# Decoder layer, feed-forward stage: scale steps spread over products, gated rows rounded in halves, four integer buffers

### Which function is being tuned?

```python
def activation_quant(x):                      # to 8 bits, per row
    s = 127 / clip(max(abs(x), axis=-1), 1e-5)
    return clip(round(x * s), -128, 127) / s
def bit_linear(x, w):                         # weight_quant: ternary, one scale per matrix
    return activation_quant(x) @ weight_quant(w).T
y = layernorm(x)
h = silu(bit_linear(y, w_gate)) * bit_linear(y, w_up)   # 1024 x 2048
h = ln_weight * h * rsqrt(mean(h * h, axis=-1) + 1e-6)
out = x + bit_linear(h, w_down)               # 1024 x 512
```

### Which lines change?

The second batch's row scales, until now done at step 3, are done in three parts at steps 4, 5 and 6, and the rows' rounding and transposes start one step later. The Newton step of the hidden scales has a step of its own (18), the rest follows at step 19, with the down scale after the inverse scale. Rounding and integers of a tile go in halves of 1024 columns at the steps listed; the integers and their transposes have four buffers each in place of two. All four tiles of batch 0 are rounded before the products end and three are transposed. In the tail, ScalarE empties a tile's bank before it rounds the next tile, and VectorE adds and empties among the second hidden scales.

```diff
-        hq, hT = k.sb("hidden_int", [P, 2, FF], BF16, c), k.sb("hidden_intT", [P, 2, FC, P], BF16, c)
+        hq, hT = k.sb("hidden_int", [P, TB, FF], BF16, c), k.sb("hidden_intT", [P, TB, FC, P], BF16, c)
...
-        HID_ROUND = {20: 0, 23: 1, 26: 2}
-        HID_INT = {22: 0, 25: 1, 28: 2}
-        HID_TR = {25: 0, 28: 1}
+        ROWS_AT = 8
+        HID_ROUND = {21: (0, 0), 22: (0, 1), 23: (1, 0), 24: (1, 1), 26: (2, 0), 27: (2, 1), 29: (3, 0), 30: (3, 1)}
+        HID_INT = {22: (0, 0), 23: (0, 1), 24: (1, 0), 25: (1, 1), 27: (2, 0), 28: (2, 1), 30: (3, 0), 31: (3, 1)}
+        HID_TR = {25: 0, 28: 1, 31: 2}
...
             def transpose_hidden(t):
-                pe.wait_ge(s["h_int"], t + 1)
                 for hf, read in enumerate(("h_eva", "h_evv")):
+                    pe.wait_ge(s["h_int"], 2 * t + hf + 1)
...
-                if 7 <= i < 7 + TB:
-                    transpose_rows(TB + i - 7)
+                if ROWS_AT <= i < ROWS_AT + TB:
+                    transpose_rows(TB + i - ROWS_AT)
                 if i in HID_TR:
                     transpose_hidden(HID_TR[i])
             for t in range(NT):
                 down(t)
-                if t + 2 < NT:
+                if 3 <= t + 2 < NT:
                     transpose_hidden(t + 2)
...
-            def round_hidden(t):
+            def round_hidden(t, hf):
                 act.wait_ge(s["h_inv"], t // TB + 1)
-                round_product(nc, H[:, :, t, :], inv[:, t:t + 1], H[:, :, t, :], k).then_inc(s["round"], 1)
+                half = H[:, 2 * hf:2 * hf + 2, t, :]
+                round_product(nc, half, inv[:, t:t + 1], half, k).then_inc(s["round"], 1)
...
             def evacuate_hidden(t):
                 act.wait_ge(s["h_tr"], 2 * t + 1)
-                if t >= 2:
-                    act.wait_ge(s["down"], t - 1)
+                if t >= TB:
+                    act.wait_ge(s["down"], t - TB + 1)
...
             square(STEPS - 1)
-            for t in range(2, NT):
+            for t in range(3, NT):
+                evacuate_hidden(t)
                 if t + 1 < NT:
-                    round_hidden(t + 1)
-                evacuate_hidden(t)
+                    round_hidden(t + 1, 0)
+                    round_hidden(t + 1, 1)
...
-            def row_scales(b):
+            def row_scales(b, part):
                 tiles = slice(b * TB, b * TB + TB)
                 chain.sync()
-                chain.link(nc.vector.tensor_scalar(xdq[:, tiles], xs[:, tiles], 1e-5, 1.0 / 127.0, ALU.max, ALU.mult))
-                chain.step(nc.vector.tensor_scalar(scg[:, tiles], xdq[:, tiles], wdq[:, 0:1], None, ALU.mult))
-                chain.step(nc.vector.tensor_scalar(scu[:, tiles], xdq[:, tiles], wdq[:, 1:2], None, ALU.mult))
-                chain.link(nc.vector.reciprocal(xs[:, tiles], xdq[:, tiles]))
-                dve.sem_inc(s["y_inv"], 1)
+                if part == 0:
+                    chain.step(nc.vector.tensor_scalar(xdq[:, tiles], xs[:, tiles], 1e-5, 1.0 / 127.0, ALU.max, ALU.mult))
+                elif part == 1:
+                    chain.step(nc.vector.tensor_scalar(scg[:, tiles], xdq[:, tiles], wdq[:, 0:1], None, ALU.mult))
+                    chain.step(nc.vector.tensor_scalar(scu[:, tiles], xdq[:, tiles], wdq[:, 1:2], None, ALU.mult))
+                else:
+                    chain.link(nc.vector.reciprocal(xs[:, tiles], xdq[:, tiles]))
+                    dve.sem_inc(s["y_inv"], 1)
...
-            def integers(t):
-                dve.wait_ge(s["round"], t + 1)
-                if t >= 2:
-                    dve.wait_ge(s["h_tr"], 2 * (t - 1))
-                take_round_off(nc, H[:, :, t, :], hq[:, t % 2, :].rearrange("p (j c) -> p j c", j=NJ))\
+            def integers(t, hf):
+                dve.wait_ge(s["round"], 2 * t + hf + 1)
+                if t >= TB:
+                    dve.wait_ge(s["h_tr"], 2 * (t - TB) + hf + 1)
+                take_round_off(nc, H[:, 2 * hf:2 * hf + 2, t, :],
+                               hq[:, t % TB, 1024 * hf:1024 * hf + 1024].rearrange("p (j c) -> p j c", j=2))\
                     .then_inc(s["h_int"], 1)
...
                 if i < TB:
                     row_maximum(TB + i)
-                if i == TB - 1:
-                    row_scales(1)
+                elif i < TB + 3:
+                    row_scales(1, i - TB)
                 last = i - 3
                 if last >= 0 and last % TB == TB - 1:
                     maximum(last)
                 if i == HALF + 1:
                     square_total(0)
                 if i == HALF + 2:
+                    hidden_root(0)
+                if i == HALF + 3:
                     hidden_scales(0)
                 if i in HID_INT:
-                    integers(HID_INT[i])
+                    integers(*HID_INT[i])
                 if i in HID_TR:
                     evacuate_hidden(HID_TR[i])
             square_total(1)
             maximum(STEPS - 1)
+            add(0)
+            hidden_root(1)
+            evacuate_hidden(3)
             hidden_scales(1)
-            for t in range(NT):
+            add(1)
+            for t in range(2, NT):
                 if t + 2 < NT:
-                    if t + 2 > 2:
-                        integers(t + 2)
+                    integers(t + 2, 0)
+                    integers(t + 2, 1)
                     evacuate_hidden(t + 2)
                 add(t)
```

More of the change, by code:

```diff
@@ L1672, in transpose_hidden @@
                         last = nc.tensor.transpose(b16[:, n * P:n * P + P],
-                                                   hq[:, t % 2, (8 * hf + n) * P:(8 * hf + n + 1) * P], k.ident16[:, :])
+                                                   hq[:, t % TB, (8 * hf + n) * P:(8 * hf + n + 1) * P], k.ident16[:, :])
                     last.then_inc(s["h_tr"], 1)
@@ L1684, in down @@
                 for n in range(FC):
-                    last = nc.tensor.matmul(p_o[t % 2][:, :], hT[:, t % 2, n, :], wdT[:, n, :], start=n == 0,
+                    last = nc.tensor.matmul(p_o[t % 2][:, :], hT[:, t % TB, n, :], wdT[:, n, :], start=n == 0,
                                             stop=n == FC - 1)
@@ L1742, in square @@
                 nc.scalar.activation(sq, H[:, j, t, :], ACT.Square, accum_out=ssq4[:, t, j:j + 1]).then_inc(s["ssq"], 1)
-            def round_hidden(t):
+            def round_hidden(t, hf):
                 act.wait_ge(s["h_inv"], t // TB + 1)
-                round_product(nc, H[:, :, t, :], inv[:, t:t + 1], H[:, :, t, :], k).then_inc(s["round"], 1)
+                half = H[:, 2 * hf:2 * hf + 2, t, :]
+                round_product(nc, half, inv[:, t:t + 1], half, k).then_inc(s["round"], 1)
             def evacuate_hidden(t):
                 act.wait_ge(s["h_tr"], 2 * t + 1)
-                if t >= 2:
-                    act.wait_ge(s["down"], t - 1)
-                nc.scalar.activation(hT[:, t % 2, 0:8, :].rearrange("p n c -> p (n c)"), p_t[0][:, :].bitcast(BF16),
+                if t >= TB:
+                    act.wait_ge(s["down"], t - TB + 1)
+                nc.scalar.activation(hT[:, t % TB, 0:8, :].rearrange("p n c -> p (n c)"), p_t[0][:, :].bitcast(BF16),
                                      ACT.Copy).then_inc(s["h_eva"], 1)
@@ L1772, in _ @@
                     normalise(TB + i)
-                if 7 <= i < 7 + TB:
-                    evacuate_rows(TB + i - 7)
+                if ROWS_AT <= i < ROWS_AT + TB:
+                    evacuate_rows(TB + i - ROWS_AT)
                 if i in HID_ROUND:
-                    round_hidden(HID_ROUND[i])
+                    round_hidden(*HID_ROUND[i])
                 if i in HID_TR:
@@ L1827, in _ @@
                 weight(i)
-                if 4 <= i < 4 + TB:
-                    round_rows(TB + i - 4)
+                if ROWS_AT - 3 <= i < ROWS_AT - 3 + TB:
+                    round_rows(TB + i - ROWS_AT + 3)
                 if i == HALF + 1:
@@ L1892, in square_total, with hidden_root @@
                 nc.vector.tensor_scalar(ssq[:, tiles], ssq[:, tiles], FF * RMS_EPS, None, ALU.add).then_inc(s["total"], 1)
+            def hidden_root(b):
+                tiles = slice(b * TB, b * TB + TB)
+                dve.wait_ge(s["total"], b + 1)
+                dve.wait_ge(s["h_root"], b + 1)
+                newton_step(nc, chain, ssq[:, tiles], hr[:, tiles], tmp[:, tiles])
             def hidden_scales(b):
                 tiles = slice(b * TB, b * TB + TB)
-                dve.wait_ge(s["total"], b + 1)
                 chain.sync()
                 chain.link(nc.vector.tensor_reduce(amax[:, tiles], amax8[:, tiles, :], AX.X, ALU.max))
-                dve.wait_ge(s["h_root"], b + 1)
-                newton_step(nc, chain, ssq[:, tiles], hr[:, tiles], tmp[:, tiles])
                 chain.link(nc.vector.scalar_tensor_tensor(amax[:, tiles], amax[:, tiles], ROOT, hr[:, tiles], ALU.mult,
@@ L1903, in hidden_scales @@
```

(18 more changed lines are left out.)

### Where does the old version spend its time?

The page is one execution under the profiler, slowest core; times in us unless marked ns, Lnnn a source line. Parts: engine busy times, 40 slices in busy tenths (PEclk is TensorE's granted clock), DMA queues, the critical chain, the costliest instruction groups (busy, mean ns, idle before and its releaser), DMA issues. The chain is left out here.

```text
span 1045.9 us, 17030 instructions
## 1 busy us (share of the span) xinstructions
PE 926.8 (89%) x5614; PEld 682.1 (65%) x5614; DVE 718.9 (69%) x1612; ACT 581.3 (56%) x1172; POOL 305.9 (29%) x217
## 2 busy tenths in 40 slices
PE   6987786898999899899988369999999999869888
PEld 5866675686888788788876226666666666534344
DVE  3421663677777676867774877888888888676783
ACT  3337140455545454544451366888878888557763
POOL 0113000000000000000000007888988898347640
PEclk9989888999999999999999668999999999989989
DMA  5899532101100100100000599687767741290001
GB/s 178 274 373 334 190 101 87 35 1 61 31 2 20 50 20 0 56 14 20 0 11 1 141 316 241 169 201 189 211 203 194 195 131 34 47 228 8 1 21 61
DMA packets 94291, 116.35 MB, mean 111 GB/s; under 512 B 32672, under 2 KB 61984, under 8 KB 94112
## 3 DMA queue, kind: packets, MB, share of 16 engines
q1 hardware_dynamic: 85216, 83.72, 28.9%
q0 software_dynamic: 9024, 31.99, 9.5%
HBM read 83.18 MB, written 26.21 MB: 105 GB/s over the span
## 5 line engine op out<-in xcount | busy, mean ns | idle before, releaser
L1450 DVE CUSTOM_DVE_ANT_0 xprobs<-xscore,mask_half 128x1024 f32<-128x1024 f32 x128 | 155.2, 1215 | 9.4 <-PE xscore L1349 5.8
L1304 POOL DMA_DIRECT2D ffn_weight_rows<-in_wg x8 | 5.8, 725 | 514.4 <-POOLq L1041 514.4
L1408 ACT ACTIVATE xprobs<-xprobs,xneg_max 128x1024 f32<-128x1024 f32 x128 | 146.3, 1143 | 5.0 <-DVE xneg_max L1450 4.8
L1362 PE MATMUL xtrans<-identity,xprobs 128*128 128x128 f32 x1024 | 135.7, 276 | 4.2 <-ACT xprobs L1408 2.1
L1362 PEld LDWEIGHTS xtrans<-identity,xprobs 128*128 128x128 f32 x1024 | 119.2, 142 | 26.5 <-ACT xprobs L1408 8.8
L808 ACT ACTIVATE probsT_hi<-trans_bank 128x128 fp32r<-128x128 f32 (+3 forms) x128 | 55.3, 432 | 135.6 <-PE trans_bank L726 76.4
L1461 DVE COPY xprobsT<-xtrans 128x512 f32<-128x512 f32 x128 | 88.5, 691 | 42.7 <-issue 22.1
L1419 ACT ACTIVATE xprobsT<-xtrans 128x512 f32<-128x512 f32 x128 | 76.4, 597 | 58.3 <-PE xtrans L1362 56.9
L1349 PE MATMUL xscore<-packed_k,packed_q 128*128 128x512 f32 x256 | 98.0, 467 | 11.8 <-PEq L1041 9.1
L798 ACT ACTIVATE probs<-probs,neg_max 128x512 f32<-128x512 f32 (+3 forms) x128 | 71.9, 561 | 44.2 <-DVE neg_max L895 41.4
L1310 POOL TENSOR_SCALAR ffn_weight_rows<-ffn_weight_rows 128x1024 f32<-128x1024 f32 x24 | 87.4, 3643 | 2.2
(11 more groups left out here) (228 smaller groups left out, 2167.5 us busy)
## 6 DMA issues: line engine op xcount, KB each, us to landing
packed_k<-keys_split SPq DMA_DIRECT2D x32, 512.0 KB, 12.7
packed_q<-queries_split SPq DMA_DIRECT2D x32, 256.0 KB, 5.4
keys_split<-key_hi SPq DMA_DIRECT2D x16, 256.0 KB, 4.6
keys_split<-key_lo SPq DMA_DIRECT2D x16, 256.0 KB, 6.1
ctx_rows<-in_wg POOLq DMA_DIRECT2D x8, 512.0 KB, 9.2
ctx_rows<-in_wu POOLq DMA_DIRECT2D x8, 512.0 KB, 7.7
values_scratch<-value_out SPq DMA_DIRECT2D x16, 256.0 KB, 2.3
ctx_rows<-in_wd POOLq DMA_DIRECT2D x8, 512.0 KB, 7.5
```

The costliest lines, as they stand in the source:

```text
L1362: last = nc.tensor.transpose(p_t[hp][:, h2, t * P:t * P + P], S[u % 2][:, (2 * hp + h2) * HT + t, lb * P:lb * P + P], k.ident[:, :])
L1408: nc.scalar.activation(sl, sl, ACT.Exp, bias=nmax[:, u % 2, i:i + 1], scale=-1.0, accum_out=den[:, u % 2, i:i + 1]).then_inc(s["exp"], 1)
L1450: nc.vector.tensor_tensor_reduce(S[u % 2][:, i, :], p_s[i % 2][:, :], mask[UNITS[u][1]][:, i % HT, :], -1.0, BIG, ALU.add, ALU.min, nmax[: ...
```

### What were the times without the change?

| | before |
|---|---|
| time, median of 3 | 1044.63 us (1041.29 to 1048.45) |
| profiled execution: time / span | 1048.61 / 1045.9 us |
| TensorE matmul busy | 926.8 us, 89% |
| VectorE busy | 718.9 us, 69% |
| ScalarE busy | 581.3 us, 56% |
| GpSimd busy | 305.9 us, 29% |
| 943-952 us: TensorE busy, granted clock | 6.53 us, 0.81 |
| 972-980 us | 5.83 us, 1.00 |
| 980-990 us | 7.59 us, 1.00 |
| 990-1003 us | 13.00 us, 1.00 |
| 1003-1015 us | 7.91 us, 0.93 |
| 1015-1046 us | 27.70 us, 0.92 |

### Did it help?

Change in run time: -0.63%.

The changed kernel takes 1037.73 us (median of 11 runs, 1035.8 to 1043.43), the kernel before 1045.28 us (median of 11, 1041.29 to 1048.45). The ratio is 0.9937, 95% interval 0.992 to 0.9954: 6.6 us faster, 4.8 to 8.4. That is less than 1%, but clear of noise.

A forecast was written before the change was run, and what follows sets the result against it. The prediction took TensorE to set the pace and the end of the feed-forward stage, losing time in three places. Gains of 2.5 + 2 + 5.8, about 10 us, took 1044.6 to 1034 us, range 1028.5 to 1040.

The forecast's parts named there:

- 2.5 us at the row scales: Second batch's row scales: dealing them over three steps removes most of TensorE's 2.47 us wait; two groups return to full clock.
- 2 us from the first hidden scales to the end of the products: First hidden scales: most of TensorE's 2.32 us wait goes, though a fourth tile's work joins the products; 2 us gained.
- 5.8 us behind the products: After the products: 4.09 us wait cut to 2, plus 1.8 and 1.0 without lower clock, plus 0.9 for moved transposes.
- I leave about 1.5 us of stall: Row scales: stall expected to remain because their last part falls together with a row maximum of 2.28 us.
- with root and scales apart, and the 2.08 us rounding in halves, most of this goes: First hidden scales: most of TensorE's 2.32 us wait, from maximum and scales standing in one step, was to go.
- about a full step of work in each step: Products after the first hidden scales: load expected on ScalarE and VectorE once the fourth tile's work is added.
- The waits left were put at 2 us: Tail: of 4.09 us of TensorE waiting, 2 us stay, as the chain of scales grows by an add and an evacuation.
- the lower clock on the transposes at 1.0 us: Tail: 1.0 us gained as transposes no longer run at the lower clock, where they took 1.89 us.
- the wait of the second batch's first tile: Tail: the prediction said the second batch's first tile made TensorE wait 4.09 us after the products.
- covering the second scales by three down products: Tail: with four tiles integerised before, three down products (10.9 us) cover the second scales instead of two.

### Why was the prediction partly right and where it failed?

The forecast was 1034 us, 10 us faster, made of 2.5 us at the row scales, 2 us from the first hidden scales to the end of the products, and 5.8 us behind the products. Measured were 1037.7 us, 6.6 us faster by the ratio; the direction, and the range of 1028.5 to 1040, held. The forecast gain was half as large again as the measured one, and one of the three terms had the wrong sign. In the two traces the three stretches gave 3.6, -0.8 and 5.7 us, 8.5 in all: the first term was too small, the second too large.

**The main cause.** The kernel is faster because two pieces of VectorE's work no longer hold up work that TensorE waits for: the second batch's row scales, now dealt over three steps, and the integers of tile 3, which before the change stood behind the second hidden scales though they need nothing of them. The kernel before with these two orders alone changed, with two buffers, whole tiles and three tiles rounded among the products, took 1038.18 us, ratio 0.9938 (0.9921 to 0.9955); the whole change has 0.9937 (0.992 to 0.9954). What the rest of the change adds (the fourth tile among the products, the halves, the four buffers, the scale steps set apart) is too small for these runs to measure; by the two intervals some 2.5 us either way could hide there. Each order alone gave a part: the row scales dealt out 0.9978 (0.9959 to 0.9996), the three operations ahead of the second hidden scales 0.9974 (0.9953 to 0.9995).

**Row scales, forecast 2.5 us, measured 3.6 in the pair of traces, 2.1 to 3.8 over all six kernels with dealt scales.** The mechanism was right: the wait of 2.47 us went, and with it the lower clock behind it, at which two groups had taken 1.81 and 1.91 us instead of 1.03. The step that was mis-sized is "I leave about 1.5 us of stall", for the last part in the step with the four-tile maximum of 2.28 us: 0.44 us was left. With the row scales dealt out alone, the stretch up to step 13 fell from 28.84 to 25.53 us. The low end of the spread comes from a new wait, told below.

**First hidden scales to the last product, forecast 2 us gained, measured 0.8 lost (25.86 to 26.68 us).** This step failed: "with root and scales apart, and the 2.08 us rounding in halves, most of this goes". The third tile's transposes, 0.9 us, moved into the stretch; they left the tail, so in the sum they cancel. Without them the stretch would be about as long as before (26.68 - 0.9 = 25.8 against 25.86), so the waits did not shrink as a whole: 2.32, 0.64 and 1.61 us became 1.16, 0.88, 0.38, 0.88, 0.16 and 0.29. What the runs show of the reasons:
- At the scales, the work was split but not made less. The root's Newton step still came behind the 2.28 us maximum in the same step. Its first operation, on four columns, took 1.14 us where 0.75 before, and the down scale 1.08 us where 0.23 before; in the changed kernel both ended with a GpSimd multiplication. The wait of 2.32 us became 1.16 and 0.88. VectorE before:

```profile
976.81 0.75 DVE L1552 TENSOR_TENSOR newton<-rstd 128x4 f32<-128x4 f32 x1
...
978.60 0.23 DVE L1904 TENSOR_SCALAR down_scale<-hid_scale,ffn_weight_dequant 128x4 f32<-128x4 f32 x1
```

- Behind the scales, ScalarE and VectorE were both nearly full. Silu, square and a rounded half repeat on ScalarE every 2.31 us without a gap, where a product step needs 1.73. With nearly all of that rounding left out, the stretch fell by 1.3 us, to 25.38. With three maxima on VectorE cut from 2.28 us to 0.21 us instead, it stayed at 26.64; but there VectorE's integers grew to 1.73 us each, waiting for GpSimd, so VectorE was not relieved. Which of the two sets the pace is not shown beyond the 1.3 us. The prediction saw "about a full step of work in each step" for both engines and still booked a gain.

Rounding whole tiles in place of halves left the stretch at 26.49 us.

**Tail, forecast 5.8 us, measured 5.67 (43.23 to 37.56 us).** The size was right: 4.09 us of waiting became 1.57, the lower clock behind it (transposes 1.89 us, a down product 5.46 instead of 3.62) did not come, and one tile's transposes had moved away. The waits left were put at 2 us, and the lower clock on the transposes at 1.0 us, which is 0.8 by the rows (1.89 - 1.06). The reason given was wrong in part, and the size is partly luck. The prediction took the 4.09 us for the wait of the second batch's first tile. It was tile 3's, the last of the first batch, whose integers stood behind the second scales without needing them. It credited the fourth tile's integers, finished among the products, with covering the second scales by three down products; in the trace those integers end at 1001.4 us, 4 us after the first down product began. With that tile still rounded behind the products, and only three operations moved ahead of the scales on VectorE, the tail took 38.98 us: 4.25 of the 5.67 us, and 0.9 of the other 1.4 are the transposes that the stretch before it pays for.

**From 8.5 us in the two traces to 6.6 us in the timed runs.** The interval of the timed gain reaches to 8.4 us, so part may be chance. A wait that the change opens may explain some of it. With the row scales dealt out, GpSimd rounds the second batch's rows only after six multiplications with ln_weight. When it begins these multiplications late, TensorE waits ahead of the row transposes. They began 7.5 to 8.5 us after the first gate product in three profiled runs of kernels with dealt scales, and no such wait was seen; 8.7, 9.7 and 9.9 us after it in three others, and the waits were 0.75, 1.84 and 2.02 us. In five of the six the profile names the transfer of ln_weight as what GpSimd had waited for. The changed kernel's profiled run was one of the first three. How often each case comes in the timed runs was not measured.

### What carries over to other kernels?

Before buffers are added or work is cut into halves, look at what stands in the queue of the engine that releases the bottleneck: an operation whose inputs are long there, behind a chain that it does not need, can be moved ahead of it. Here one such move (a tile's integers, with an evacuation and an add) and the dealing of four small operations over three steps gave as much as the whole change, 0.9938 against 0.9937. When work is moved under the bottleneck engine, add up the period of each helper engine for one step; one that needs more than the bottleneck's step (here 2.31 against 1.73 us) can set the pace, and relieving it alone gives little when another is nearly as full (here 1.3 us of 26.7). Price a wait together with the clock behind it: after waits of 2.47, 3.02 and 4.09 us the groups that followed took 1.7, 1.4 and 2.6 us longer from start to start than at full clock.

### What did the runs show of the hardware?

Tiny VectorE operations that began beside a GpSimd multiplication ended with it. VectorE's timeline after, and GpSimd's:

```profile
970.17 1.14 DVE L1552 TENSOR_TENSOR newton<-rstd 128x4 f32<-128x4 f32 x1
...
973.74 1.08 DVE L1917 TENSOR_SCALAR down_scale<-hid_scale,ffn_weight_dequant 128x4 f32<-128x4 f32 x1 [0.16 <-DVE hid_inv_scale L1914]
...
1005.40 0.15 DVE L1552 TENSOR_TENSOR newton<-rstd 128x4 f32<-128x4 f32 x1
```

```profile
970.02 1.27 POOL L1811 TENSOR_TENSOR ffn_hidden<-ffn_hidden,ln_weight 128x512 f32<-128x512 f32 x1
973.53 1.27 POOL L1811 TENSOR_TENSOR ffn_hidden<-ffn_hidden,ln_weight 128x512 f32<-128x512 f32 x1 [2.24 <-ACT xattn_out L1743]
```

The trace agrees with the Trainium skill, page "SBUF — State Buffer", section "Who interferes with whom": a VectorE instruction with two SBUF inputs, or in a mode that uses two ports, contends with a GpSimd instruction that reads SBUF for the port pair that the two engines share, and the one that is issued later waits for the other's whole instruction. In which mode the down scale ran, the trace does not show. That the maxima keep their 2.28 us throughout agrees with the same section, by which a reduction does not contend.

Waits of equal length were not followed by equal clocks. A wait of 2.32 us at the first hidden scales was followed by a group of 1.04 us in the kernel before and by two of 1.89 and 1.88 us in the one in which the two orders alone were changed, behind the same operations. In the tail, 4.09 us were followed by slow groups in both profiled runs that had them. What such groups cost depends on what limits the stretch. At the first hidden scales they took 1.7 us more from start to start, and the stretch was 26.13 us instead of the 25.85 to 25.86 of the three other profiled kernels with the same work there, as later waits shrank. In the tail, no later wait was left to shrink: the transposes and the down product took 2.6 us more.
